# Two engines issue the block moves of the first attention

**Profiler page.** The page is one execution under the profiler, slowest core; times in us unless marked ns, Lnnn a source line. Parts: engine busy times, 40 slices in busy tenths (PEclk is TensorE's granted clock), DMA queues, the critical chain, the costliest instruction groups (busy, mean ns, idle before and its releaser), DMA issues. The chain is left out here.

```text
span 4142.6 us, 81397 instructions
## 1 busy us (share of the span) xinstructions
PE 3606.2 (87%) x24716; PEld 3302.8 (80%) x24716; DVE 3054.3 (74%) x5555; ACT 2695.1 (65%) x5427; POOL 1792.5 (43%) x1239
## 2 busy tenths in 40 slices
PE   5999899998999999999857699989999999984994
PEld 4888888888888888898846588878878878873994
DVE  4787777877778777787749688787887888873553
ACT  4666667766667666666622277777877778753773
POOL 2676665666666657567620301102111011105665
PEclk9999999999999999999978899999999999986997
DMA  4655556555565655655520100000000000024663
GB/s 132 167 128 151 156 144 168 133 152 152 137 179 131 160 147 137 173 136 142 131 80 21 59 2 25 2 25 26 1 26 2 25 25 1 4 83 173 223 224 123
DMA packets 247953, 425.35 MB, mean 103 GB/s; under 512 B 53168, under 2 KB 220080, under 8 KB 241968
## 3 DMA queue, kind: packets, MB, share of 16 engines
q1 hardware_dynamic: 244416, 411.37, 35.7%
q0 software_dynamic: 3072, 8.39, 0.6%
HBM read 176.86 MB, written 39.32 MB: 52 GB/s over the span
## 5 line engine op out<-in xcount | busy, mean ns | idle before, releaser
L411 POOL TENSOR_TENSOR a_pt_lo<-a_pt_lo,a_pt_hi 128x768 fp32r<-128x768 f32 (+1 forms) x512 | 1050.0, 2086 | 696.5 <-ACT a_pt_hi L579 696.5
L1463 DVE TENSOR_TENSOR a_pt_lo<-a_ps_t,a_pt_hi 128x384 fp32r<-128x384 f32 (+1 forms) x1024 | 572.0, 586 | 181.6 <-ACT a_pt_hi L1404 180.4
L689 DVE CUSTOM_DVE_ANT_0 a_prob<-a_ps_s,a_mask 128x832 f32<-128x832 f32 x512 | 503.5, 1013 | 119.3 <-DMA a_pt_lo<-a_prob 87.9
L1404 ACT CAST a_pt_hi<-a_ps_t 128x384 fp32r<-128x384 f32 (+1 forms) x1024 | 470.2, 515 | 163.1 <-PE a_ps_t L1326 161.4
L424 PE MATMUL a_ps_o<-a_pt_hi,a_v_hi 128*128 128x256 f32 x1664 | 491.0, 295 | 45.6 <-POOL a_pt_lo L411 44.2
L1326 PE MATMUL a_ps_t<-a_ident,a_prob 128*128 128x128 f32 x3328 | 498.9, 285 | 26.4 <-DVE a_pt_lo L1463 15.7
L1481 DVE CUSTOM_DVE_ANT_0 a_prob<-a_ps_s,a_mask 128x804 f32<-128x804 f32 x512 | 486.8, 988 | 43.4 <-PE a_ps_s L1319 20.3
L678 DVE STREAM_TRANSPOSE a_prob<-a_prob 128x1664 f32<-128x1664 f32 x256 | 485.6, 1897 | 20.3 <-issue 19.9
L584 ACT ACTIVATE a_prob<-a_prob,a_negmax 128x1664 f32<-128x1664 f32 x256 | 431.5, 1686 | 89.7 <-DVE a_negmax L696 89.3
L424 PE MATMUL a_ps_s<-a_k_hi,a_q_hi 128*128 128x416 f32 x1024 | 394.8, 386 | 101.9 <-DVE a_top L689 99.9
L1326 PEld LDWEIGHTS a_ps_t<-a_ident,a_prob 128*128 128x128 f32 x3328 | 375.3, 144 | 129.1 <-DVE a_pt_lo L1463 91.3
(11 more groups left out here) (278 smaller groups left out, 8731.1 us busy)
## 6 DMA issues: line engine op xcount, KB each, us to landing
a_pt_lo<-a_prob SPq DMA_DIRECT2D x2048, 104.0 KB, 2.2
f_w_raw<-in_w SPq DMA_DIRECT2D x23, 1536.0 KB, 6.6
f_w_raw<-in_w SPq DMA_DIRECT2D x23, 768.0 KB, 8.3
a_wq_g<-in_wq SPq DMA_DIRECT2D x32, 512.0 KB, 3.7
a_wo_g<-in_wo SPq DMA_DIRECT2D x32, 512.0 KB, 3.6
ctx_own<-in_ctxT SPq DMA_DIRECT2D x8, 1664.0 KB, 7.6
a_ctx_lo<-ctx_own SPq DMA_DIRECT2D x8, 1664.0 KB, 8.5
a_ctx<-in_ctxT SPq DMA_DIRECT2D x8, 1664.0 KB, 7.1
```

The costliest lines, as they stand in the source:

```text
L411: nc.gpsimd.tensor_tensor(lo, f(lo), f(hi), ALU.subtract).then_inc(pt_low, 1)
L689: nc.vector.tensor_tensor_reduce(prob[head % SIDES][:, q, k].rearrange("p (c k) -> p c k", c=2), ps_s[:, 2 * c:2 * c + 2, 0:CW0], maskt[:, ...
L1404: nc.scalar.copy(pt_hi[head % 2][:, k0:k0 + w, q * P:(q + 1) * P], ps[:, 0:w * P].rearrange("p (k s) -> p k s", k=w)).then_inc(high_ok, 1)
L1463: nc.vector.tensor_tensor(pt_lo[head % 2][:, k0:k0 + w, q * P:(q + 1) * P], ps_t[:, bank, 0:w * P].rearrange("p (k s) -> p k s", k=w), f(p ...
```

**Timings so far.**

| what | before |
|---|---|
| time, median of 3 | 4137.96 us |
| profiled execution, its time / its span | 4144.73 us / 4142.6 us |
| PE, DVE, ACT, POOL busy, share of the span | 87%, 74%, 65%, 43% |
| granted TensorE clock, mean, of full speed | 0.949 |
| from 100 to 2050 us: PE, DVE, ACT, POOL busy | 1796.26, 1519.83, 1329.46, 1273.27 us of 1950 |
| the same stretch: DMA share, GB/s | 0.58, 149 |
| block moves: count, KB each, median from issue to landing | 2048, 104.0, 2.2 us |

**Reference program.**

```python
q = _rmsnorm(q, qn_w)                       # (b, 16, 256, 128)
k = _rmsnorm(k, kn_w)                       # 4 groups, repeated for 16 heads
scores = jnp.einsum('bhsd,bhed->bhse', q, k) * scale + attention_mask[:, None]
probs = jax.nn.softmax(scores.astype(jnp.float32), axis=-1)
out = jnp.einsum('bhse,bhed->bhsd', probs, v)
...
x = x + _L0_xattn_ref(_layernorm(x, axis=-1), ctx_2048, mask, Wq, bq, Wk, bk, Wv, bv, Wo, qn_w, kn_w)
```

**Patch.** SyncE issues the moves of block rows 0 to 2 (12 of 16), ScalarE those of block row 3 (4 of 16), on its own queue. The step stands in ScalarE's list at the head of the odd slot, behind the extra steps that begin it and ahead of the exponential of tile t+1, with the same two waits as SyncE's. The moves count on the same semaphore.

```diff
-            orders["act"] += more("act", "begin") + [one("exp", t + 1), one("row", pv), one("exp", t + 2)] + more("act", "last")
+            orders["act"] += more("act", "begin") + [one("move", head), one("exp", t + 1), one("row", pv), one("exp", t + 2)] + more("act", "last")
...
+        def blocks_of(eng, i, rows):
+
+            to = f(pt_lo[i][:, :, :, :]).rearrange("p (q a) k j -> p q a (k j)", a=P // SQ)
+            for a in rows:
+                for c in range(P // SQ):
+                    eng.dma_start(to[c * SQ:(c + 1) * SQ, :, a, :],
+                                  prob[i][a * SQ:(a + 1) * SQ, :, c * CW0:(c + 1) * CW0]).then_inc(moved[i], 16)
...
-                        blocks_of(n, n % SIDES)
+                        blocks_of(sp, n % SIDES, range(P // SQ - 1))
...
-                    if kind == "ctx":
+                    if kind == "move":
+                        act.wait_ge(pv_done, (nb * PAIRS + n - SIDES) * 4 + 4 + CP)
+                        stand(act, act_passed)
+                        act.wait_ge(turned, nb * TILES + QT * n + QT)
+                        stand(act, act_passed)
+                        blocks_of(act, n % SIDES, [P // SQ - 1])
+                    elif kind == "ctx":
```

More of the change, by code:

```diff
@@ L233, in first_attention @@
          turned, pt_high, pt_low, high_ok, pv_done, taken, inv_ok, squared, k_var, k_rstd, k_norm, wkv_kept, ctx_kept, q_var,
-         q_rstd, q_norm, v_high, v_split, x_done, x_stored, dve_passed, pool_passed, sp_passed) = (
+         q_rstd, q_norm, v_high, v_split, x_done, x_stored, dve_passed, pool_passed, sp_passed, act_passed) = (
             sem(n) for n in ("const_in", "mask_in", "const_set", "const_ok", "qn_scaled", "ctx_in", "x_in_s", "wkv_in", "wq_in",
@@ L239, in first_attention @@
                              "k_rstd", "k_norm", "wkv_kept", "ctx_kept", "q_var", "q_rstd", "q_norm", "v_high",
-                             "v_split", "x_done", "x_stored", "dve_passed", "pool_passed", "sp_passed"))
+                             "v_split", "x_done", "x_stored", "dve_passed", "pool_passed", "sp_passed", "act_passed"))
         bank_free = [sem(f"bank_free{i}") for i in range(TURN_BANKS)]
@@ L291, in _ @@
             sp.dma_start(x_out[:, :, :], x[0].rearrange("(t p) h -> p t h", p=P)).then_inc(moved[1], CM)
[L293 to L299, removed]
             def batch(part, b, order):
```

**Forecast.** In the first attention, the four-link chain from softmax tile to TensorE's next product was the limit, SyncE's issuing among its longest links. 85 us removed, less 20 handed back and 15 for later exponentials: 4138 - 50 = 4088 us, range 4045 to 4170.

**Effect.** Run time went down by 0.65%.

The kernel after takes 4112.6 us (median of 4 runs, 4108.16 to 4114.43) against 4137.28 us before (now the median of 4). The medians lie 24.7 us apart; the ratio is given as 0.9935, 95% interval 0.9919 to 0.9951, which makes it 27 us (20 to 34). The spans of the two profiled executions, 4142.6 and 4112.3 us, lie 30.3 us apart; the granted TensorE clock is the same in them (0.949 and 0.950).

What follows compares the result with a forecast made beforehand.

Steps and rivals of the forecast that it cites:

- SyncE's burst of issues set the last landing: First attention, softmax tile's way to TensorE: issuing sixteen moves, 10.96 us, is among the longest links; four fewer save 2.7 us.
- 85 us removed: First attention: nearly all waits of VectorE (84.5 us) and ScalarE (82.3 us) for moves could go, at most about 85 us.
- The 20 us that other work hands back: Of the 85 us removed, TensorE, GpSimd and VectorE, busy themselves, give back 20 us.
- The 15 us for later exponentials: ScalarE's four issues, 2.7 us, delay a head's first exponential and VectorE's transposition by up to 2.4 us; 15 us lost.
- The rival, that the two engines' issues are served one after the other: Last landing no earlier, exponentials some 3 us late, 1 us a head stays: 128 us, 4266 us; chance of slower 0.22.

**Why the prediction was right in direction and about twice too large.**

The forecast was 4088 us; 4112.6 us were measured, against 4137.28 us before. Below, a gain is measured by the distance from one head's normalisation (VectorE's multiplication of the head's output by the reciprocals of its sums) to the next, summed over the 8 batches. The kernel has 16 heads a batch, in four groups of four.

**The main cause: the last of a head's moves lands earlier. It does so in two ways, and the first is the one forecast: SyncE's burst of issues set the last landing, and it has four issues fewer.** The gain, 44 us, sits in the third head of each group, and 29.1 us of it in three of these four heads. With SyncE's twelve moves cut into sixteen instructions again, ScalarE still issuing its four, these 29.1 us went to 1.4 us. It did not come from the second queue as such, nor from fewer bytes on the first. With the four moves left out altogether and ScalarE issuing nothing, the kernel took 4109.9 us, as fast as the changed one within the error.

**The second way was not forecast: in one head a batch the four moves no longer stand behind a large load.** The kernel with sixteen instructions in SyncE's burst still took only 4120.99 us, some 20 us under the kernel before: summed over all heads the gain fell only from 29.1 us to 19.3 us, as about half of what the shorter burst wins is handed back by the heads that follow. Of these 19.3 us, 16.4 us lie in the third head of the second group. There SyncE issues the 1664 KB load of the next batch's context just ahead of its moves, and ScalarE's four moves go out before or with it. The maximum that waits for the moves started 3.1 to 4.7 us behind SyncE's last issue in the kernel before, and 1.9 to 2.4 us with ScalarE's four moves out and SyncE's burst at sixteen. With the load left out too, that head's gain fell from 16.4 us to 1.0 us. From the issue of the load to the last landing of SyncE's moves it took 15.2 us in the kernel before (median), 13.8 us in the changed kernel and 13.5 us with the burst at sixteen. So in the changed kernel that head got its 15.0 us because less data stood behind the load, whatever the number of issues. Without the load it gains as much (15.6 us) by the shorter burst.

**The step that was mis-sized: "85 us removed", nearly all of the waits for moves.** VectorE's waits for moves went from 84.5 us to 35.5 us, so 49 us, and the heads that got shorter did so by 44 us. The prediction took the average of 2.6 us a wait and a burst shorter by 2.7 us, and let nearly all of the waits go. That average hid two kinds: in the kernel before 7 waits of 6 to 8 us, once in each of seven batches, make up 48 us of the 84.5, and 26 of 0.2 to 2.5 us the rest. The small ones went away; of the long ones 12 us did. They belong to the head whose moves SyncE issues late, behind its wait for TensorE and behind the 1664 KB load, and 2.7 us can't take 7 us away. Beside the average stood a longest wait of 8.0 us; the list of the single waits would have shown it.

**The 20 us that other work hands back: the size came out, but from another engine, so that is luck.** 18 us came back in the heads that follow a shortened one. The prediction named TensorE, GpSimd and VectorE, busy themselves. It is largely ScalarE's list of steps: with half of the query norm's squares left out of both kernels, those heads handed back 5 us, and the two kernels lay 37.5 us apart rather than 24.7 (by the ratios 38 rather than 27). These squares stand ahead of the rounding and behind an exponential, which itself waits for the copy of a row, so the moves landed earlier and waited for ScalarE (landed at some 1032.6 us, rounded at 1036.85 us, in the fourth batch).

**The 15 us for later exponentials did not come.** The step was that ScalarE issues its four moves between the last rounding and the exponential, 2.7 us in its way. In the trace they run under the roundings (issues at 1023.50 to 1026.18 us, roundings at 1023.21 to 1026.45, the exponential at 1026.35), and where ScalarE was idle they fill the time in which it would wait for the maximum: its wait for that grew from 79.1 to 148.7 us and among VectorE's waits none for an exponential appeared. In 6 places, 9.0 us in all, the exponential started late with nothing in the profile to wait for but ScalarE's own issues. The kernel without these issues took 4109.9 us against 4112.6, so the sum of their cost is below what the runs can tell.

**The rival, that the two engines' issues are served one after the other, is excluded.** It would have kept the last landing where it was. In one stretch twelve moves of SyncE took 7.68 us and four of ScalarE 1.39 + 1.27 us: 0.64 and 0.67 us each. Over all bursts SyncE's twelve took 8.05 us (median), 0.67 us each, where its sixteen alone took 10.9 us, 0.68 each. The page "DMA: Bandwidth & Descriptors" of the Trainium skill says, under "Issuing engines are not separate DMA queues", that starting DMAs on several engines at once only saves the time that the sequencer takes to start them. Away from the load the trace agrees: the 29.1 us won there went with the number of SyncE's issues, and the last landing still came 1.6 us behind SyncE's last issue. The median move even landed later, 3.0 us after its issue where it had been 2.2. Behind the 1664 KB load, once a batch, something else was won, as said: it counted how many moves' data stood behind the load's.

The sum as measured, by the distances between heads: 44 us won in the third heads, 3 in others, 18 handed back, 29 us; the forecast had 85 - 20 - 15 = 50. So the term that was too large is the first one, by 41 us, and the 15 us that did not come made up for a part of it.

**What to carry to other kernels.**

Where a queue's issues follow each other without a gap and the last landing ends a wait, count issues, not bytes: four issues given to an engine with idle time took 2.9 us off each burst here (10.9 to 8.05 us) and cost the kernel nothing to be seen. Where a large load stands just ahead of the moves, ask which of them can go out before it. Before a total of waits is taken as the gain, split it into its single waits: those longer than what the change shortens keep their rest. And look in the next slot for the in-order list that will hold an item that now comes early.

**What was not expected of the hardware.**

An engine's own DMA issues overlap its computation: ScalarE issued two moves (1023.50, 1.39 us) while it rounded (1023.21 to 1025.7), and the exponential behind them started without a gap. It isn't always so: in one place of the kernel after, from the timelines of ScalarE and its queue,

```profile
818.40 3.45 ACTq L285 DMA_DIRECT2D a_pt_lo<-a_prob  x4
821.96 1.69 ACT L590 ACTIVATE a_prob<-a_prob,a_negmax 128x1664 f32<-128x1664 f32 x1 [3.00 <-issue]
```

the exponential did wait 3.00 us for four issues of 0.86 us each, while SyncE's twelve took 8.89 us instead of the median 8.05; such places came to 9.0 us in all. Issuing a move of 52 KB took SyncE about as long as one of 104 KB: a burst of eight whole and eight half moves took 10.9 us (median), and so did one of sixteen whole ones.
